# A bias matmul with 128 contraction rows instead of 64 in a graph layer

### What is the reference?

```python
deg = adj.sum(-1)                      # rdeg likewise, of the transposed adjacency
ctx = matmul(adj, hs @ Wadj.T + badj) / deg_c[..., None]
ctx = ctx + matmul(radj, hs @ Wrev.T + brev) / rdeg_c[..., None]
ctx = ctx + hs @ Wself.T + bself
agg = einsum('bij,bijr->bir', adj, E[rels])
rel = agg @ Wr.T + br * deg[..., None]
rel = rel + ragg @ Wrr.T + brr * rdeg[..., None]
out = layernorm(x + ctx + rel)
```

### What does the change do?

`bias_rhs` and `factors` are allocated with 128 partitions instead of 64. Rows 64 to 127 of `bias_rhs` are set to zero once; for `factors` the limits in the table are zero in those rows, so that the clamp gives zeros. The matmul's line is as it was and now has 128 rows.

```diff
-        bias_rhs = sb("bias_rhs", [KB, H], fp32r)
+        bias_rhs = sb("bias_rhs", [P, H], fp32r)
...
-        factors = [sb(f"factors{s}", [KB, G, N], fp32r) for s in range(2)]
+        factors = [sb(f"factors{s}", [P, G, N], fp32r) for s in range(2)]
...
-                    wait(pe, bias_ready, 2)
+                    wait(pe, bias_ready, 3)
...
             nc.vector.memset(e_sel[:, :, :], 0.0).then_inc(e_sel_zero, 1)
+            nc.vector.memset(bias_rhs[KB:P, :].bitcast(fp32), 0.0).then_inc(bias_ready, 1)
...
-                nc.vector.tensor_scalar(factors[s][:, :, :], ps_deg[0:KB, :].rearrange("p (j n) -> p j n", j=G),
-                                        tab[0:KB, C_LIM:C_LIM + 1], tab[0:KB, C_LIM + 1:C_LIM + 2],
+                nc.vector.tensor_scalar(factors[s][:, :, :], ps_deg[:, :].rearrange("p (j n) -> p j n", j=G),
+                                        tab[:, C_LIM:C_LIM + 1], tab[:, C_LIM + 1:C_LIM + 2],
                                         ALU.max, ALU.min).then_inc(factors_done, 1)
```

### What did one profiled run look like?

The page is one execution under the profiler, slowest core; times in us unless marked ns, Lnnn a source line. Parts: engine busy times, 40 slices in busy tenths (PEclk is TensorE's granted clock), DMA queues, the critical chain, the costliest instruction groups (busy, mean ns, idle before and its releaser), DMA issues.

```text
span 285.4 us, 4952 instructions
## 1 busy us (share of the span) xinstructions
PE 274.8 (96%) x1378; PEld 238.7 (84%) x1378; DVE 207.1 (73%) x694; ACT 142.6 (50%) x297; POOL 0.2 (0%) x4
## 2 busy tenths in 40 slices
PE   7899999999999999999999999999999999999980
PEld 5768898888889888988988898898889889888960
DVE  2869777877777786877778777777868777787774
ACT  3443555546445554644555464455546445554542
POOL 0000000000000000000000000000000000000000
PEclk9999999999999999999999999999999999999996
DMA  6934030615425061432606143250624326030306
GB/s 197 358 100 149 1 110 1 194 66 149 110 84 173 0 189 68 147 110 83 174 0 195 62 147 110 88 169 0 180 77 147 110 86 172 0 110 3 110 1 224
DMA packets 27030, 31.81 MB, mean 111 GB/s; under 512 B 1030, under 2 KB 26891, under 8 KB 27019
## 3 DMA queue, kind: packets, MB, share of 16 engines
q1 hardware_dynamic: 27018, 31.67, 35.8%
HBM read 19.09 MB, written 12.58 MB: 111 GB/s over the span
## 4 chain that ended last, share of the span: by engine, by line
PE 93%; DVE 2%; DMA 2%; SPq 1%; issue 1%; ACT 0%; ACTq 0%
PE bank L374 74%; PE bank L418 8%; PE bank L387 5%; PE bank L389 4%; DMA w_self<-WselfT 2%; PE bank L411 1%; DVE stats L793 0%; SPq L297 0%; PE bank L453 0%; PE bank L455 0%; ACT y_out L533 0%; DVE t_sum L785 0%; PE bank L454 0%; ACT self_hi L521 0%; DVE odd_scratch L763 0%
## 5 line engine op out<-in xcount | busy, mean ns | idle before, releaser
L515 ACT CAST x_hi<-x_in 128x384 fp32r<-128x384 f32 x64 | 32.8, 512 | 108.2 <-PE bank L418 106.5
L785 DVE SCALAR_TENSOR_TENSOR t_sum<-bank,inv_deg,s_sb 128x384 f32<-128x384 f32 x64 | 39.5, 617 | 52.2 <-PE bank L389 49.9
L374 PE MATMUL bank<-nb_hi,x_hi 128*128 128x384 f32 x192 | 51.0, 373 | 0.0
L533 ACT ACTIVATE y_out<-t_sum,shift,rstd 128x384 f32<-128x384 f32 x63 | 44.4, 710 | 5.3 <-DVE shift L827 3.4
L374 PE MATMUL bank<-self_hi,x_hi 128*128 128x384 f32 x192 | 44.5, 338 | 1.1 <-ACT self_hi L521 1.1
L374 PE MATMUL bank<-self_lo,x_hi 128*128 128x384 f32 x192 | 44.1, 337 | 0.0
L374 PE MATMUL bank<-nb_lo,x_hi 128*128 128x384 f32 x192 | 43.9, 337 | 0.0
L374 PE MATMUL bank<-self_hi,x_lo 128*128 128x384 f32 x192 | 43.7, 336 | 0.0
L374 PE MATMUL bank<-nb_hi,x_lo 128*128 128x384 f32 x192 | 43.7, 336 | 0.0
L691 DVE TENSOR_TENSOR x_lo<-x_in,x_hi 128x384 fp32r<-128x384 f32 x64 | 35.5, 555 | 9.9 <-ACT x_hi L515 9.5
L374 PEld LDWEIGHTS bank<-nb_hi,x_hi 128*128 128x128 f32 x192 | 30.7, 188 | 12.1 <-issue 11.7
(11 more groups left out here) (62 smaller groups left out, 193.5 us busy)
## 6 DMA issues: line engine op xcount, KB each, us to landing
x_in<-x_t SPq DMA_DIRECT2D x15, 768.0 KB, 4.5
out<-y_out SPq DMA_DIRECT2D x15, 768.0 KB, 3.9
adj_in<-adj SPq DMA_DIRECT2D x16, 256.0 KB, 4.3
out<-y_out SPq DMA_DIRECT2D x4, 192.0 KB, 2.7
w_self<-WselfT SPq DMA_DIRECT2D x3, 192.0 KB, 3.7
w_adj<-WadjT SPq DMA_DIRECT2D x3, 192.0 KB, 4.0
w_rev<-WrevT SPq DMA_DIRECT2D x3, 192.0 KB, 4.8
rel<-rel_weights SPq DMA_DIRECT2D x1, 424.0 KB
```

What stands on the lines that cost most here:

```text
L374: last = nc.tensor.matmul(bank[:, 0:H], lhs[slot][:, c * N:(c + 1) * N], rhs[:, c, :], start=(n == 0 and c == 0), stop=(closed and n == le ...
L515: nc.scalar.copy(x_hi[of.slot][:, :], x_in[of.gslot][:, of.j, :]).then_inc(x_hi_done, 1)
L533: nc.scalar.activation(y_out[done.gslot][:, done.j, :], t_sum[done.gslot][:, done.j, :], ACT.Identity, bias=shift[done.gslot][:, done.j:do ...
L785: nc.vector.scalar_tensor_tensor(out=t_sum[of.gslot][:, of.j, :], in0=ps_c[of.slot][:, 0:H], scalar=inv_deg[of.gslot][:, of.j:of.j + 1], i ...
```

### What were the times without the change?

| quantity | value |
|---|---|
| time, median of 3 runs | 287.59 us (286.9 to 287.62) |
| span of the profiled execution | 285.4 us (its own device time was not recorded) |
| TensorE matmul busy | 274.8 us, 96% |
| TensorE weight loads busy | 238.7 us, 84% |
| VectorE busy | 207.1 us, 73% |
| ScalarE busy | 142.6 us, 50% |
| mean granted TensorE clock | 0.991 of full speed |
| chain of waits that ended last | TensorE matmuls 93% |
| bias product matmuls (line 418) | 64, 27.6 us, 433 ns mean |

### What was predicted before the run?

The prediction took TensorE, through the distance between matmul starts, to bound the kernel. 287.6 - 63 x 0.40 = 262.4 us, with start-up loss and new waits 262.8 us; range 260.5 to 268.

### Faster or slower?

The kernel now needs 8.2% less time.

The kernel with 128 rows took 263.68 us (median of 4 runs, 263.19 to 264.13), the kernel before beside it 287.41 us (4 runs, 286.9 to 287.62). The ratio is 0.9178, 95% interval 0.9162 to 0.9194: 23.7 us less. The profiled execution took 263.19 us and has a span of 261.4 us, 24.0 us less than the span before.

What follows compares the result with a forecast made beforehand.

Steps and rivals of the forecast that it cites:

- TensorE bounds the steady part: Steady part: TensorE has no idle stretch between matmuls; VectorE, busy 44.89 of 60 us, becomes about 83% busy and still fits.
- The excess is 0.40 us in each graph: Around the bias product, matmul starts lie 0.09 us too far apart before it and 0.31 us after, against 0.173 us each.
- The cause is the row count: At the bias product the array empties when rows change from 128 to 64 and back, so weight loads can't hide.
- The memset and the wider factors instruction are off the path: A start-up memset of 64 rows and 64 more partitions in one VectorE instruction per four graphs lengthen nothing on the path.
- The strongest way to slower: Gaps belong to accumulation order and waits, so all stay; additions cost some 0.7 us: 288.3 us; chance of slower 0.02.
- 63 x 0.40 = 25.2 us: Whole kernel: 0.40 us saved at each of 63 counted places, taking 287.6 us to 262.4 us.
- the 0.09 us before the second product: The three matmuls ahead of the bias product take 0.61 us to its start, 0.09 us too much.
- the other 0.31 us of its pair: From the bias product's start to the second nb_hi term: 1.00 us where 0.69 would do, 0.31 us too much.
- the 0.4 taken off: Some start-up loss and a few new waits raise the forecast time from 262.4 to 262.8 us.
- forecast 24.8: Whole kernel: the gain forecast in going from 287.6 us to 262.8 us, after start-up loss and new waits.

### Why was the prediction right, and where its sum was too large?

**The main cause.** TensorE paid about 0.40 us in each graph for changing from 128-row matmuls to one 64-row matmul and back. At each of the two changes the weight load began only together with its own matmul, 0.25 and 0.18 us after the load before had ended, where other loads of the step run under the matmul before them. With 128 rows (the added ones zero) there is no change, and the kernel went from 287.41 to 263.68 us. With the matmul alone put back to 64 rows and all the rest of the change kept it took 287.01 us. With a second 64-row product beside the first it took 297.51 us, 0.168 us more in each of 62 graphs; with the same second product moved between 128-row matmuls 322.38 us, another 0.401 us in each. These two kernels have the same matmuls and differ in the number of changes. What the engine waits for at a change no record names.

The Trainium skill, page "TensorEngine Tiling (Array Packing)", section "Key Properties", says that changing the tiling mode drains TensorE. The runs agree that a change is what costs, at 0.40 us for a pair; no run shows that TensorE drains at it, or that the 64-row matmul, for which the kernel asks for no tiling, runs in another mode. The section "When to Use Tiling" of the same page of the Trainium skill names a contraction of up to 64 rows as the case for row tiling, two-fold at 64. The times fit a border there: with 96 rows the kernel took 263.58 us, like the one with 128, and with 64 rows 287.01 us. Nothing between 64 and 96 rows, or below 64, was measured.

**The forecast, point by point.**

- TensorE bounds the steady part. Right: the matmuls still follow one another without a pause, a step is 3.71 us instead of 4.10, and VectorE, forecast to be 83% busy, was busy 49.23 of 60 us, 82%. No new wait lengthened the steady step; one came in the first step after the start-up (last point).
- The excess is 0.40 us in each graph, read from the distances between matmul starts. Right within about a hundredth: from graph 2's bias product to the last one it is 276.13 - 22.53 = 253.60 us before and 252.02 - 22.25 = 229.77 us after, 23.83 us less over 61 graphs, 0.391 us each.
- The cause is the row count, by a change from 128 to 64 and back. The runs show the change as the cause. That the array empties at it, as the forecast put it, is argued and not shown: the records show loads that are not hidden, and do not tell what they wait for.
- The memset and the wider factors instruction are off the path. Right: 378 ns once, and 794 instead of 789 ns sixteen times. With the memset ahead of it the first warm-up matmul began at 2.01 us instead of 1.35, and yet the matmuls of the third graph began at 17.91 us instead of 17.93.
- The strongest way to slower, that the gaps belong to the order of accumulation and to waits, fell: order and waits around the product are the same in the kernels of 263.68 and 287.01 us.
- The term that was too large is 63 x 0.40 = 25.2 us, from which only 0.4 us was taken off for the start-up and new waits. The count is right: 64 products, of which the first two stand side by side and share one pair of changes. But the spans differ by 24.0 us, 1.2 us less than 25.2, and three places account for it.
  - From graph 2's bias product to the last one the gain was 23.83 us, where 61 x 0.40 is 24.40. The first of these steps gained only 0.22 us (22.53 to 26.86 before, 22.25 to 26.36 after), with a new wait for VectorE's `x_lo` in it; the other 60 gained 23.61 us, 0.39 each.
  - Ahead of graph 2's bias product the forecast counts one pair and the 0.09 us before the second product, 0.49 us; the gain was 0.28. The program has graph 2's own product wait there for ScalarE's copy of graph 0's. In both kernels its first matmul began 0.15 us after that copy had ended, so it came 0.41 us after the start of the matmul before it (20.20 to 20.61) instead of 0.22 (20.57 to 20.79).
  - Behind the last bias product the forecast counts the other 0.31 us of its pair. TensorE did gain 0.29 of it: the second matmul behind the bias product began 0.41 us after that product's start instead of 0.70. But VectorE was later, not earlier: its last `t_sum` began 1.41 us after that start instead of 1.31, and TensorE then waited 3.49 us for VectorE's `verdict` instead of 3.11. From the bias product's start to the end of the span it took 9.38 us instead of 9.27, 0.11 more.

  The three fall short by 0.57, 0.21 and 0.42 us, together 1.2; with the 0.4 taken off, 0.8 us are missing from the forecast 24.8. The medians of the times lie another 0.3 us closer together, 23.7 us.

The lines for the start-up, first the kernel before, then the kernel after, with the new wait last:

```profile
20.16 0.48 ACT L554 COPY s_sb<-bank 128x384 f32<-128x384 f32 x1 [1.14 <-PE bank L418]
20.79 0.77 PE L374 MATMUL bank<-self_hi,x_hi 128*128 128x384 f32 x3
```

```profile
19.98 0.48 ACT L554 COPY s_sb<-bank 128x384 f32<-128x384 f32 x1 [0.98 <-PE bank L418]
20.61 0.77 PE L374 MATMUL bank<-self_hi,x_hi 128*128 128x384 f32 x3
23.00 0.47 PEld L374 LDWEIGHTS bank<-nb_hi,x_lo 128*128 128x128 f32 x3 [0.21 <-DVE x_lo L692]
```

### What carries over to other kernels?

When a matmul that contracts over 64 rows stands alone among matmuls of 128 rows, its price is not only its own length but also two changes, here 0.40 us together for a product that otherwise costs 0.17 us. Filling its operands with zero rows up to the neighbours' size cost 5 ns in each weight load, a memset of 378 ns in the start-up and 5 ns in each of sixteen VectorE instructions; the memset and the wider instructions changed the time by nothing that could be resolved (287.01 us with them and a 64-row matmul, 287.12 in the kernel before). Filling up to 96 rows was enough. If it can't be filled up, put such products side by side, so that one pair of changes serves several. Look for it in the distances between matmul starts and in the idle time of the weight loads: TensorE's busy time was 96% of the span with and without the gaps. All this was measured for fp32r matmuls with 128 stationary columns and 384 moving ones.

### What did the runs show of the hardware that was not expected?

Ninety-six rows were enough. The product's matmul was then 340 ns long in the median instead of 334, its load 188 ns, and the time of the kernel, 263.58 us, that of 128 rows.

The 64-row product is not slow beside its own kind: in the pair side by side the second had its load hidden and took 0.34 us, like any 128-row matmul. And a pair of changes cost the same whether one or two 64-row products stood between: 0.40 us read from the starts in the kernel before, 0.09 + (1.18 - 5 x 0.173) = 0.40 us in the same way with two products side by side (151.63 to 152.24, then 152.24 to 153.42 us), and 0.401 us from the times of the two kernels that differ in the order alone.

A change of rows is not the only place at which a load stays idle. In the start-up of the kernel after, two fp32 products that make the bias rows follow one another, both with 128 rows and 64 stationary columns, and yet these loads stand 0.19 and 0.18 us after the ones before:

```profile
16.06 0.14 PEld L454 LDWEIGHTS bank<-rel,e_sel 128*64 128x64 f32 x1 [0.19 <-issue]
16.38 0.14 PEld L454 LDWEIGHTS bank<-rel,e_sel 128*64 128x64 f32 x1 [0.18 <-issue]
```

Whether the type, the 64 columns or something else does that was not tried.
